# Householder tridiagonalisation with columns carried at a free scale, and a square sum of its own below 65 rows

### What is the reference?

```python
# A = adj (120 x 120); features = relu(layernorm(x)), x is 128 x 120 x 512
degv = A.sum(axis=0) + A.sum(axis=1) - jnp.diagonal(A)
dinv = jax.lax.stop_gradient(degv ** (-0.5))
Ln = dinv[:, None] * (jnp.diag(degv) - A) * dinv[None, :]
_, U = jnp.linalg.eigh(Ln)
agg = jnp.einsum('vn,bvd->bnd', U, features)
h = jax.nn.relu(agg @ W1 + b1)
out = h @ W2 + b2
...                                  # attention over out, giving z
return jnp.einsum('nv,bvd->bnd', U, z) + z
# then x + that, layernorm, relu, a product with adj, bias, and x again
```

### What was edited?

`COLUMN_A` is no longer multiplied by the inverse norm: the column is kept at a free scale, and `scale_back` holds the factor for each step, which is applied where the true size is needed. `P1`, a ScalarE product with the inverse norm, is replaced by a negation that waits for `v` alone, and a scaled copy of the reflector (`U_BESIDE`) is new on ScalarE. `v` is scaled by the inverse root, the gap is a column of its own in the dots (4 instead of 3 and 2 pairs), `mcol` is computed from the two stored columns, and the old diagonal comes from a transpose instead of a product. For n of at most 64 the square sum is a product of its own, ahead of the dots, into its own PSUM bank, and ScalarE takes the root directly from there; the reciprocal of the sum is taken later.

```diff
@@ -49,14 +49,14 @@
     PIVOT_CAP = 2.0 ** 40
     COUNT_LIMIT = N // 2 + 1
     DELTA = 1e-12
+    OWN_SQUARE = 64
 
 
     (ROW_SUM, COLUMN_SUM, OWN_WEIGHT, BOTH_SUMS, DEGREE, DEGREE_INV_ROOT, BN_VAR_EPS, BN_INV_STD, BN_SCALE,
      BN_SHIFTED, Z_SQUARED, Z_INV_NORM, LOW_END, BELOW, CHOSEN, LAMBDA, SMALLEST, MINUS_LAMBDA,
      FIRST_SIGN, FIRST_HEAVIER, HEAVIER_SIGN, SIGN, COLUMNS) = range(23)
-    (HALF_SIGN, INV_S, SIGNED_HALF_S, INV_ROOT, ROOT, DCOL, INV_U1, INV_NORM, P1, UV_S, V_COL, HALF_GAP, GAP_PART,
-     CHANGE) = range(14)
-    M2, U_BESIDE, U_HAT, COLUMN_A, A_COLUMN, UNIT, ZERO = range(7)
+    (HALF_SIGN, INV_S, SIGNED_HALF_S, INV_ROOT, ROOT, INV_U1, INV_NORM, V_COL, V_GUARDED, SHARE, GAP, CHANGE) = range(12)
+    GAP_COL, D_COL, U_BESIDE, U_HAT, U_AGAIN, COLUMN_A, A_COLUMN, UNIT, ZERO = range(9)
 
     ctx = ExitStack()
     with ctx:
...
@@ -426,61 +433,91 @@
 
 
 
-                c, r = n - 1, n - 1
-                dots, pairs, s_ = bank[1][0:n, 0:3], bank[1][0:n, 3:5], bank[1][0:n, 1:2]
-                zcol, proj, half_diagonal = bank[0][0:n, 0:1], bank[2][0:n, 0:2], bank[3][0:r, 0:1]
-                (sign, inv_s, signed_half_s, inv_root, root, dcol, inv_u1, inv_norm, p1, uv_s, vcol, half_gap, gap_part,
+                r = n - 1
+                dots, pairs = bank[1][0:n, 0:4], bank[1][0:n, 4:6]
+                s_ = bank[5][0:n, 0:1] if n <= OWN_SQUARE else bank[1][0:n, 2:3]
+                zcol, proj, old_diagonal = bank[0][0:n, 0:1], bank[2][0:n, 0:2], bank[3][0:r, n - 1:n]
+                (sign, inv_s, signed_half_s, inv_root, root, inv_u1, inv_norm, vcol, guard, share, gap_,
                  change) = (reflect_cols[0:n, i:i + 1] for i in range(CHANGE + 1))
                 pre, am = pair_scratch[0:n, :], refl[0:r, COLUMN_A, n - 1:n]
 
                 dve.wait_ge(dots_done, k + 1)
-                dve.reciprocal(inv_s, s_).then_inc(inv_s_ready, 1)
+                if n > OWN_SQUARE:
+                    dve.reciprocal(inv_s, s_).then_inc(inv_s_ready, 1)
                 step(dve.tensor_scalar(sign, pairs[:, 0:1], 0.0, 0.5, ALU.is_ge, ALU.subtract))
                 signed = here()
-                if k:
-                    dve.wait_ge(dve_steps, mark['second', k - 1])
-                step(ttr(scratch[0:n, 0:3], refl[0:n, M2:U_HAT + 1, n - 1], dots, change))
-                changed = here()
+                def correct():
+                    if k:
+                        dve.wait_ge(dve_steps, mark['second', k - 1])
+                        dve.wait_ge(beside_ready, k)
+                    step(ttr(scratch[0:n, 0:4], refl[0:n, GAP_COL:U_HAT + 1, n - 1], dots, change))
+                    return here()
+
+                def scale():
+                    dve.wait_ge(dve_steps, signed)
+                    step(dve.tensor_tensor(signed_half_s, s_, sign, op=ALU.mult))
+                    return here()
+
+                if n > OWN_SQUARE:
+                    changed = correct()
+                    scaled = scale()
+                dve.wait_ge(root_ready, k + 1)
+                if n > OWN_SQUARE:
+                    step(dve.reciprocal(root, inv_root))
+                else:
+                    step(dve.reciprocal(inv_root, root))
+                inverted = here()
                 dve.wait_ge(dve_steps, signed)
-                step(dve.tensor_tensor(signed_half_s, s_, sign, op=ALU.mult))
-                scaled = here()
-
-                dve.wait_ge(root_ready, k + 1)
-                step(dve.reciprocal(root, inv_root))
+                if n <= OWN_SQUARE:
+                    step(stt(pre, root.broadcast_to([n, 2]), sign, pairs, ALU.mult, ALU.add))
+                else:
+                    dve.wait_ge(dve_steps, scaled)
+                    step(stt(pre, inv_root.broadcast_to([n, 2]), signed_half_s, pairs, ALU.mult, ALU.add))
+                half_sum = here()
+                if n <= OWN_SQUARE:
+                    scaled = scale()
+                    changed = correct()
+                    dve.wait_ge(dve_steps, inverted)
                 dve.wait_ge(z_done, k + 1)
                 dve.wait_ge(dve_steps, changed)
-                dve.tensor_tensor(vcol, change, zcol, op=ALU.add).then_inc(v_ready, 1)
-                dve.wait_ge(dve_steps, scaled)
-                step(stt(pre, inv_root.broadcast_to([n, 2]), signed_half_s, pairs, ALU.mult, ALU.add))
-                dve.wait_ge(dve_steps, here())
-                step(stt(u1_norm[0:n, k, :], root.broadcast_to([n, 2]), sign, pre, ALU.mult, ALU.add))
-                dve.wait_ge(dve_steps, here())
+                stt(vcol, zcol, change, inv_root, ALU.add, ALU.mult).then_inc(v_ready, 1)
+                dve.wait_ge(dve_steps, half_sum)
+                if n <= OWN_SQUARE:
+                    dve.wait_ge(dve_steps, scaled)
+                    step(stt(u1_norm[0:n, k, :], inv_root.broadcast_to([n, 2]), signed_half_s, pre, ALU.mult, ALU.add))
+                else:
+                    step(stt(u1_norm[0:n, k, :], root.broadcast_to([n, 2]), sign, pre, ALU.mult, ALU.add))
+                normed = here()
+                if n <= OWN_SQUARE:
+                    dve.reciprocal(inv_s, s_).then_inc(inv_s_ready, 1)
+                dve.wait_ge(dve_steps, normed)
                 dve.reciprocal(reflect_cols[0:n, INV_U1:INV_NORM + 1], u1_norm[0:n, k, :]).then_inc(inv_u1_ready, 1)
 
+                dve.wait_ge(inv_u1_ready, k + 1)
+                dve.tensor_tensor(refl[0:r, U_HAT:U_AGAIN + 1, r - 1], am.broadcast_to([r, 2]), inv_u1[0:r].broadcast_to([r, 2]),
+                                  op=ALU.mult).then_inc(u_ready, 1)
                 dve.wait_ge(proj_done, k + 1)
+                step(stt(share, inv_norm, proj[:, 0:1], proj[:, 1:2], ALU.mult, ALU.add))
+                shared = here()
                 dve.wait_ge(inv_s_ready, k + 1)
-                step(dve.tensor_tensor(Db[0:n, k + 1:k + 2], proj[:, 0:1], inv_s, op=ALU.mult))
+                step(stt(Db[0:n, k + 1:k + 2], inv_s, proj[:, 0:1], root, ALU.mult, ALU.mult))
                 measured = here()
-                dve.wait_ge(inv_u1_ready, k + 1)
-                dve.tensor_tensor(refl[0:r, U_BESIDE:U_HAT + 1, r - 1], am.broadcast_to([r, 2]), inv_u1[0:r].broadcast_to([r, 2]),
-                                  op=ALU.mult).then_inc(u_ready, 1)
+                dve.wait_ge(guarded, k + 1)
+                dve.wait_ge(u_ready, k + 1)
+                dve.wait_ge(dve_steps, shared)
+                stt(refl[0:r, COLUMN_A, r - 1:r], refl[0:r, U_HAT, r - 1:r], share[0:r], guard[0:r], ALU.mult, ALU.add).then_inc(a_ready, 1)
+                dve.tensor_tensor(scale_back[0:n, k + 1:k + 2], inv_norm, root, op=ALU.mult).then_inc(scale_ready, 1)
+
+                dve.wait_ge(old_diagonal_done, k + 1)
                 dve.wait_ge(dve_steps, measured)
-                step(stt(uv_s, inv_norm, proj[:, 1:2], Db[0:n, k + 1:k + 2], ALU.mult, ALU.add))
-                dve.wait_ge(p1_ready, k + 1)
-                dve.wait_ge(u_ready, k + 1)
-                dve.wait_ge(dve_steps, here())
-                stt(refl[0:r, COLUMN_A, r - 1:r], refl[0:r, U_HAT, r - 1:r], uv_s[0:r], p1[0:r], ALU.mult, ALU.subtract).then_inc(a_ready, 1)
-
-                dve.wait_ge(old_diagonal_done, k + 1)
-                step(stt(half_gap[0:r], Db[0:r, k + 1:k + 2], 0.5, half_diagonal, ALU.mult, ALU.add))
+                step(dve.tensor_scalar(gap_[0:r], Db[0:r, k + 1:k + 2], old_diagonal, -1.0, ALU.add, ALU.mult))
                 halved = here()
                 dve.wait_ge(a_ready, k + 2)
-                step(dve.tensor_tensor(dcol[0:r], refl[0:r, COLUMN_A, r - 1:r], refl[0:r, A_COLUMN, r - 1:r], op=ALU.add))
+                dve.wait_ge(scale_ready, k + 1)
+                step(stt(refl[0:r, D_COL, r - 1:r], refl[0:r, COLUMN_A, r - 1:r], scale_back[0:r, k + 1:k + 2],
+                         refl[0:r, A_COLUMN, r - 1:r], ALU.mult, ALU.add))
                 dve.wait_ge(dve_steps, halved)
-                step(dve.tensor_tensor(gap_part[0:r], refl[0:r, U_HAT, r - 1:r], half_gap[0:r], op=ALU.mult))
-                mark['parts', k] = here()
-                dve.wait_ge(dve_steps, here())
-                step(stt(refl[0:r, M2, r - 1:r], gap_part[0:r], -2.0, dcol[0:r], ALU.mult, ALU.add))
+                step(dve.tensor_tensor(refl[0:r, GAP_COL, r - 1:r], refl[0:r, U_HAT, r - 1:r], gap_[0:r], op=ALU.mult))
                 mark['second', k] = here()
 
             for k in range(STEPS):
...
@@ -488,7 +525,8 @@
 
             step(dve.tensor_copy(V[:, :], refl[:, U_HAT, 0:STEPS][:, ::-1]))
             mark['reflectors'] = here()
-            step(dve.tensor_scalar(u1_norm[0:1, STEPS, 1:2], refl[0:1, COLUMN_A, 0:1], -1.0, None, ALU.mult))
+            link(dve.tensor_scalar(u1_norm[0:1, STEPS, 1:2], refl[0:1, COLUMN_A, 0:1], -1.0, None, ALU.mult))
+            step(dve.tensor_tensor(u1_norm[0:1, 0:STEPS + 1, 1], u1_norm[0:1, 0:STEPS + 1, 1], scale_back[0:1, :], op=ALU.mult))
```

(42 more changed lines are left out.)

### What does the profiler show before the change?

One profiled execution on the slowest core, in us unless ns is written; L12 is line 12 of the kernel. 1 busy time (PEld: TensorE's weight loads), 2 busy tenths in 40 slices (PEclk: granted clock), 3 DMA queues, 4 the chain that ended last, 5 costly groups with the idle time before them and its releaser, 6 DMA issues.

```text
span 649.9 us, 11386 instructions; the slowest of 8 cores (648.5 to 649.9 us)
## 1 busy us (share of the span) xinstructions
PE 438.5 (67%) x2454; PEld 340.9 (52%) x2454; DVE 546.3 (84%) x3565; ACT 298.5 (46%) x942; POOL 213.9 (33%) x712
## 2 busy tenths in 40 slices
PE   1888888877776655544257673670036999999993
PEld 1766666655554433322257563550024788888871
DVE  2888888888888888888898998999973789999982
ACT  0344443444444444444467571221002677778873
POOL 6343444333333333333324330001001134444443
PEclk9999999999999999999996585555556999999997
DMA  6900000000000000000000000000000001001112
GB/s 100 213 3 1 2 1 2 1 2 1 2 1 2 2 1 2 1 2 1 2 1 2 1 2 0 2 1 1 0 1 1 0 2 30 25 25 30 31 46 62
DMA packets 7108, 9.74 MB, mean 15 GB/s; under 512 B 2317, under 2 KB 2949, under 8 KB 7039
## 3 DMA queue, kind: packets, MB, share of 16 engines
q1 hardware_dynamic: 7039, 9.01, 5.9%
HBM read 5.07 MB, written 3.93 MB: 14 GB/s over the span
## 4 chain that ended last, share of the span: by engine, by line
DVE 46%; PE 28%; ACT 10%; POOL 8%; issue 8%; POOLq 0%; DVEq 0%; ACTq 0%
PE bank L1184 10%; DVE inv_pivots L549 7%; DVE Qt L553 5%; DVE refl L381 4%; PE bank L1189 4%; PE bank L1190 3%; PE bank L1191 3%; ACT reflect_cols L1035 3%; POOL A L944 3%; DVE reflect_cols L437 3%; ACT reflect_cols L1028 2%; ACT urow_outer L1017 2%; DVE u_norm L381 2%; DVE piv L634 2%; PE bank L1225 2%
## 5 line engine op out<-in xcount | busy, mean ns | idle before, releaser
L1028 ACT ACTIVATE reflect_cols<-reflect_cols 119x1 f32<-119x1 f32 (+58 forms) x118 | 23.9, 203 | 126.5 <-DVE reflect_cols L437 126.5
L1035 ACT ACTIVATE reflect_cols<-reflect_cols,deltaI 118x1 f32<-118x1 f32 (+58 forms) x118 | 45.6, 386 | 56.3 <-DVE reflect_cols L458 56.3
L1184 PE MATMUL bank<-refl,hident 119*119 119x1 f32 (+58 forms) x236 | 42.7, 249 | 35.0 <-POOL refl L948 35.0
L549 DVE RECIPROCAL inv_pivots<-Qt 120x14 f32<-120x14 f32 x354 | 60.7, 213 | 0.3
L944 POOL TENSOR_TENSOR A<-A,urow_outer 118x118 f32<-118x118 f32 (+58 forms) x118 | 36.0, 305 | 66.1 <-ACT urow_outer L1017 66.1
L1184 PE MATMUL bank<-refl,reflect_cols 119*119 119x2 f32 (+58 forms) x236 | 42.9, 250 | 21.9 <-DVE reflect_cols L452 20.1
L1184 PEld LDWEIGHTS bank<-refl,hident 119*119 119x119 f32 (+58 forms) x236 | 32.6, 193 | 45.2 <-POOL refl L948 45.1
L941 POOL TENSOR_TENSOR mcol<-reflect_cols 118x1 f32<-118x1 f32 (+58 forms) x118 | 21.8, 185 | 104.9 <-DVE reflect_cols L480 102.6
L1184 PEld LDWEIGHTS bank<-refl,reflect_cols 119*119 119x119 f32 (+58 forms) x236 | 32.6, 193 | 42.9 <-DVE reflect_cols L452 42.8
L1184 PE MATMUL bank<-refl 119*119 119x5 f32 (+58 forms) x236 | 43.1, 253 | 15.9 <-DVE refl L381 14.7
L1184 PEld LDWEIGHTS bank<-refl 119*119 119x119 f32 (+58 forms) x236 | 32.6, 193 | 34.3 <-DVE refl L381 32.7
(11 more groups left out here) (418 smaller groups left out, 1455.5 us busy)
## 6 DMA issues: line engine op xcount, KB each, us to landing
x_all<-in_x_dram SPq DMA_DIRECT2D x4, 960.0 KB, 16.9
out_dram<-o SPq DMA_DIRECT2D x16, 240.0 KB, 2.5
w_s<-in_L_gnn_W_dram SPq DMA_DIRECT2D x2, 256.0 KB
b_s<-in_L_gnn_b_dram SPq DMA_DIRECT2D x1, 240.0 KB
wo_s<-in_L_gnn_wo_w_dram SPq DMA_DIRECT2D x1, 60.0 KB
gwb<-in_L_gnn_g_w_dram SPq DMA_DIRECT2D x1, 60.0 KB
phb<-in_L_gnn_ph_w_dram SPq DMA_DIRECT2D x1, 60.0 KB
thb<-in_L_gnn_th_w_dram SPq DMA_DIRECT2D x1, 60.0 KB
```

Source lines behind the costliest of these rows:

```text
L549: step(dve.reciprocal(inv_pivots[:, s, :], Qt[:, i - 1, s, :]))
L1028: act.activation(reflect_cols[0:n, INV_ROOT:INV_ROOT + 1], reflect_cols[0:n, INV_S:INV_S + 1], ACT.Sqrt).then_inc(root_ready, 1)
L1035: act.activation(reflect_cols[0:r, P1:P1 + 1], reflect_cols[0:r, V_COL:V_COL + 1], ACT.Identity, scale=reflect_cols[0:r, INV_NORM:INV_NORM ...
L1184: return te.matmul(dst, lhsT, rhs, start=True, stop=True)
```

### How fast was the old version?

| what | value |
|---|---|
| time, median of 3 runs | 651.93 us |
| the profiled execution: its own time, and its span | 651.63 us, 649.9 us |
| spans of the 8 cores | 648.5 to 649.9 us |
| busy share of the span: PE, PEld, DVE, ACT, POOL | 67%, 52%, 84%, 46%, 33% |
| chain that ended last, by engine | DVE 46%, PE 28%, ACT 10%, POOL 8%, issue 8% |
| root (L1028), P1 (L1035), x118 each: mean of one | 203 ns, 386 ns |
| `mcol` on GpSimd (L941), x118: mean of one | 185 ns |

### Faster or slower?

New time over old: 1.0027, so close to no change.

The changed kernel takes 653.64 us (median of 8 runs, 653.09 to 654.03), the kernel before 651.99 us on the same chips: a ratio of 1.0027, 95% interval 1.0016 to 1.0038. It is slower by 1.7 us, where 11 us less had been forecast. The profiled execution took 653.92 us with a span of 652.2 us.

What follows compares the result with a forecast made beforehand. Each of 118 steps was taken as a dependent round trip, bounded by the column loop with few rows and the matrix loop with many; 7.6 us plus 3.3 us made 11 us off 651.9, so 641 us, range 634 to 650.

Steps and rivals of the forecast that it cites:

- The root comes 0.1 us earlier below 65 rows: Column loop, few rows: root ends near 0.85 us after the column began instead of 0.96, a gain of 0.1 us.
- Against this stand a product more, v 0.15 us later, and more DVE instructions; 0.12 us net per step, 7.6 us: Column loop, 63 steps: extra product ahead of dots and DVE work before the norm leave 0.12 us net gain each, 7.6 us.
- P1, 0.39 us, leaves the path, and the column can follow a share formed straight from the reciprocal: Column loop, few rows: the ScalarE product of 0.39 us drops off the path ahead of the next column.
- With many rows the saved P1 is mostly hidden, the old diagonal's transpose saves 0.1 us, 0.06 us for 55 steps, 3.3 us: Matrix loop, many rows: transpose 0.38 against product 0.55 us, 0.1 us counted; 0.06 us for 55 steps, 3.3 us.
- The way to a slower kernel: Later mcol and the copy ahead of the root lengthen both loops 0.05 us over 118 steps: 658 us; chance of slower 0.10.

### Why was the prediction wrong?

The forecast was 641 us, 11 us less than before; the kernel took 653.64 us, 1.7 us more. The main cause is that the two halves of the change work against each other. With the own square product taken out and the rest of the change kept, the kernel took 648.78 us, 3.2 us less than before; with it, 653.64 us. So the own square costs 4.9 us, nearly all of it below 65 rows, and more than eats what the free scale saves. The place is the stretch from column to norm: 1.40 us before (median of the 62 small steps), 1.41 us without the own square, 1.51 us with it. The free scale shortens the other stretch, from norm to next column, from 0.92 to 0.84 us. Some microseconds more lay in the order of two sets of waits: put right, with the own square still in, they give 646.84 us.

- **The root comes 0.1 us earlier below 65 rows.** True, and more: the root ended 0.71 us after the column at 31 rows (0.96 us before, at 32 rows). But the round trip to ScalarE had been the shadow in which DVE computed the correction and the scaled sum. With the own square the root is there about when the dots are: at 56 rows it ended 0.81 us after the column, and DVE's first instruction on the dots began at 0.84 us. So the three instructions of correction and scaled sum, and v, stand in the open, between root and norm. At 56 rows the norm begins 1.64 us after the column, 1.53 us with the own square taken out, 1.47 us before the change. The dots themselves are later too: DVE's first instruction on them began 0.07 us later than without the own square, in the median of 33 to 56 rows. How the 0.10 us divides between this and the instructions in the open was not tried.
- **Against this stand a product more, v 0.15 us later, and more DVE instructions; 0.12 us net per step, 7.6 us.** This is the step that failed, and in its sign: the 62 small steps went from 146.28 to 149.14 us, 0.05 us more each. v came 0.34 us later at 56 rows (1.50 against 1.16 us), more than twice the term given. 0.24 us of this is there with the own square taken out too, since v is now multiplied by the inverse root and waits for it; the own square adds 0.10 us, since the correction stands behind dots that end later (four PE instructions, 0.55 us) and v waits for the correction. That the correction is on the path was shown by leaving it out below 65 rows: 645.04 us, 0.13 us less in each of these steps.
- **P1, 0.39 us, leaves the path, and the column can follow a share formed straight from the reciprocal.** P1 left (ScalarE's part of the chain fell from 10% to 7%), but it was worth only 0.07 us from norm to column. Share, the factor of the reflector in the next column, takes 0.20 us in its place, and the column began 0.13 us after share's end although all was there. The reason is the order of the waits. Before, the wait for P1 was written first and released last, and the column began 0.03 us after P1's end; in the changed kernel the wait released last is that for share, and it is written last, so that it is not the one carried by the instruction. Writing the wait for share first brought 653.64 us down to 649.03 us; the same for v brought 646.84 us. Neither moving `Db`, the new diagonal entry, out of the gap (661.52 us) nor exchanging the operands (653.63 us) did this, so it is neither issue nor the kind of operand.
- **With many rows the saved P1 is mostly hidden, the old diagonal's transpose saves 0.1 us, 0.06 us for 55 steps, 3.3 us.** The direction was right and the size too large: 54 steps gained 1.1 us (144.88 to 143.76 us). The price of the transpose, 0.38 against 0.55 us, was a piece of the chain, from the end of the product to the start of the dots; the transpose read there took 0.52 us itself. The old diagonal's transpose took 0.34 to 0.42 us at 76 to 80 rows and the product before it 0.41 to 0.43 us: about 0.05 us less, half the term. And the matrix loop got longer at another place: `mcol` waits for the end of four DVE instructions behind the column instead of three, began 0.86 us after the column instead of 0.62 us (medians), and takes 284 instead of 185 ns. With `mcol` formed 0.5 us earlier (from other columns) the large steps fell by another 3.7 us and the whole to 648.36 us; part of that can be GpSimd's hold on DVE, below.
- **The way to a slower kernel** had been named by its right elements, `mcol` behind both scaled columns and the copy ahead of the root, but at 658 us, both loops 0.05 us longer in all 118 steps. The trace of the changed kernel shows where the copy matters: from 64 down to 40 rows the root began 0.04 us after the square's end, so the copy had no part. Under 36 rows it began 0.20 us after the copy's start in every step, while the distance from the square's end grew to 0.13 us at 3 rows, and the reciprocal of the root began 0.03 us after the root's end. So the copy held the root back there by up to 0.09 us, an estimate from these two distances.
- **GpSimd's hold on DVE** was not in the sum. In the changed kernel `Db`, whose two tensor inputs lie in SBUF, stands right ahead of the column and often starts just after GpSimd's update of A. At 103 rows:

```profile
61.74 0.41 POOL L983 TENSOR_TENSOR A<-A,urow_outer 103x103 f32<-103x103 f32 x1 [0.52 <-ACT urow_outer L1056]
...
61.92 0.17 DVE L494 RECIPROCAL reflect_cols<-u_norm 103x2 f32<-103x2 f32 x1
...
62.44 0.40 POOL L989 TENSOR_TENSOR A<-A,mrow_outer 103x103 f32<-103x103 f32 x1
62.49 0.37 DVE L388 SCALAR_TENSOR_TENSOR Db<-reflect_cols,bank 103x1 f32<-103x1 f32 x1
```

`Db`, 0.21 us when free, is held until 62.86 us, where GpSimd ends at 62.84 us; the reciprocal, with one input, runs through in 0.17 us. Of the 118 `Db`, 56 took 0.23 us or more (up to 0.44 us), and each of these ended within 0.02 us of the end of an update of A. The Trainium skill, "SBUF — State Buffer", section "SBUF: two separate sides", says that a DVE instruction with two SBUF inputs and a GpSimd instruction that reads SBUF exclude each other for their whole length; in this trace `Db` is held to the end of the update, which agrees. The hold is there before the change too: at 116 rows the instruction that share has replaced, also with two inputs in SBUF, took 0.38 us. How much of the large steps' time it is was not tried.

### What carries over to other kernels?

Before an instruction is taken off the path, look at what runs in its shadow: a round trip that ends earlier uncovers work that was free, and here a root that ended about 0.25 us earlier came with a norm 0.10 us later. Where an instruction has several waits, have the one that is released last carried by the instruction itself (here: written first); it was worth 6.8 us in this kernel without a change of any instruction. And give a loop that runs beside the critical one its own sum: the large steps gained 1.1 us, and up to 3.7 us more lay in `mcol`, which had come 0.24 us later.

### What did the runs show of the hardware?

- The order in which waits stand ahead of one DVE instruction costs time: 0.13 us from the end of the releasing instruction to the start when the last released wait was not the one at the instruction, 0.03 us where it was (the column behind P1, before the change). After the reordering it was 0.06 us for the column, where `Db`'s issue stands between, and 0.09 us for v. In the chain it shows as a piece of the queue itself (DVEq L482, 0.05 us) with issue time on both sides.
- ScalarE's root of one column took 144 to 167 ns with PSUM as its input and 202 to 205 ns with SBUF as its input, at the same numbers of rows (3 to 64).
- GpSimd's product of one column took 185 ns as a `tensor_tensor` and 284 ns as a `tensor_scalar` with a scalar per row (`mcol` before and after).
- An instruction put right behind the end of a dependency can cost more than one in the gap ahead of it: `Db`, moved from ahead of the column to behind it, made the kernel 7.9 us slower, and DVE began on the dots 0.13 to 0.19 us later.
